# Three-valued weights of the second feed-forward made after the first attention, and the rows of two head groups loaded between the projection stores

**Profile.** How to read it: one execution, slowest core, us unless ns; L and a number is a source line. 1 busy time by engine, 2 the same in 40 slices (tenths; PEclk the granted TensorE clock), 3 DMA queues, 4 the chain that set the end, 5 groups by cost and what they waited for, 6 DMA issues and landing times. The chain is left out here.

```text
span 490.8 us, 9434 instructions; the slowest of 8 cores (484.2 to 490.8 us)
## 1 busy us (share of the span) xinstructions
PE 396.8 (81%) x3280; PEld 255.4 (52%) x3283; DVE 350.0 (71%) x1161; ACT 300.1 (61%) x582; POOL 177.6 (36%) x317
## 2 busy tenths in 40 slices
PE   0896968789989899898877477389999999999244
PEld 0583644445445554454446134287777777775113
DVE  3787967887898898977333766676566566664695
ACT  1375944988787887887412567416556555575374
POOL 7100076663845737303430043233435433331000
PEclk9975995999999999999977678979999999999657
DMA  8980365678500000000003000010000000000000
GB/s 183 335 197 2 84 159 60 68 177 187 89 1 3 2 1 2 1 1 2 1 30 90 1 0 0 1 54 1 3 1 0 2 2 1 0 2 1 1 1 32
DMA packets 65969, 21.84 MB, mean 45 GB/s; under 512 B 53939, under 2 KB 63562, under 8 KB 65922
## 3 DMA queue, kind: packets, MB, share of 16 engines
q1 hardware_dynamic: 64650, 19.77, 18.2%
q10 hardware_dynamic: 1272, 1.48, 1.4%
HBM read 17.76 MB, written 3.48 MB: 43 GB/s over the span
## 5 line engine op out<-in xcount | busy, mean ns | idle before, releaser
L1114 ACT ACTIVATE heads_e<-heads_psB 128x512 f32<-128x512 f32 (+3 forms) x160 | 85.7, 559 | 24.5 <-PE heads_psB L1287 22.9
L2143 ACT ACTIVATE attn_e<-attn_masked_scores,attn_negm 128x709 f32<-128x709 f32 (+5 forms) x96 | 58.4, 610 | 47.8 <-DVE attn_negm L2190 47.6
L2190 DVE CUSTOM_DVE_ANT_0 attn_masked_scores<-attn_psS,attn_mask 128x709 f32<-128x709 f32 (+5 forms) x96 | 49.4, 560 | 19.5 <-PE attn_psS L2283 9.1
L1287 PE MATMUL heads_psB<-heads_qT,heads_kT 98*128 98x197 bf16 (+2 forms) x320 | 56.5, 265 | 8.2 <-ACT heads_e L1114 8.1
L1166 DVE CUSTOM_DVE_ANT_0 heads_masked<-heads_psA,raw_mask 128x454 bf16<-128x454 f32 (+3 forms) x128 | 50.7, 424 | 13.0 <-PE heads_psA L1276 12.7
L1276 PE MATMUL heads_psA<-heads_kT,heads_qT 96*128 96x454 bf16 (+6 forms) x256 | 56.2, 303 | 1.5 <-ACT heads_qT L1090 1.0
L1306 PE MATMUL heads_psO<-heads_e,heads_v 128*32 128x197 f32 (+5 forms) x640 | 49.9, 370 | 0.4 <-POOL heads_e L1060 0.4
L1161 DVE TENSOR_REDUCE heads_mpart<-heads_psA 128x1 f32<-128x512 f32 x64 | 41.4, 652 | 3.2 <-PE heads_psA L1276 3.1
L1060 POOL TENSOR_SCALAR_AFFINE_SELECT heads_e<-heads_e 128x512 f32<-128x512 f32 (+5 forms) x54 | 28.1, 559 | 37.3 <-ACT heads_e L1114 37.3
L1287 PEld LDWEIGHTS heads_psB<-heads_qT,heads_kT 98*128 98x128 bf16 x320 | 26.3, 98 | 27.2 <-ACT heads_qT L1094 10.4
L1276 PEld LDWEIGHTS heads_psA<-heads_kT,heads_qT 96*128 96x128 bf16 (+1 forms) x256 | 19.9, 103 | 29.5 <-DVE heads_mpart L1161 14.1
(11 more groups left out here) (391 smaller groups left out, 960.3 us busy)
## 6 DMA issues: line engine op xcount, KB each, us to landing
front_w<-in_L_ffn_w SPq DMA_DIRECT2D x2, 1024.0 KB, 14.5
q_scratch<-qkv_o SPq DMA_DIRECT2D x6, 256.0 KB, 2.2
raw_raw<-q_scratch SPq DMA_DIRECT2D x32, 48.0 KB, 3.0
front_w<-in_L_ffn_w_gate SPq DMA_DIRECT2D x1, 1024.0 KB, 12.7
front_w<-in_L_ffn_w_up SPq DMA_DIRECT2D x1, 1024.0 KB, 16.8
front_w<-in_L_ffn_w_down SPq DMA_DIRECT2D x1, 1024.0 KB, 16.1
all_wc<-in_L_attn_Wc SPq DMA_DIRECT2D x1, 1024.0 KB, 9.9
all_wq<-in_L_attn_Wq SPq DMA_DIRECT2D x2, 512.0 KB, 14.0
```

Source lines behind the costliest of these rows:

```text
L1114: act.activation(e[:, s, r, B_AT[u]:B_AT[u] + B_COLS[u]], psB[:, (r + u) % 2, 0:B_COLS[u]], ACT.Exp, scale=HD ** -0.5).then_inc(s_exp, 1)
L1287: last = pe.matmul(psB[:, (r + u) % 2, at:at + cols], kT[:, s, j * P:(j + 1) * P], qT[:, r, q0:q0 + cols], start=True, stop=True)
L2143: act.activation(e[0:rows, s, hh, E_AT[j]:E_AT[j] + w], masked[0:rows, u % 4, 0:w], ACT.Exp, bias=negm[0:rows, s, u:u + 1], scale=-1.0, ac ...
L2190: dve.tensor_tensor_reduce(masked[0:rows, u % 4, 0:w], psS[0:rows, b0:b0 + w], mask[0:rows, K_AT[j]:K_AT[j] + w], -1.0, 3e38, ALU.add, ALU ...
```

**Timings so far.**

| | us |
|---|---|
| median of 2 timed runs | 503.95 (494.69 to 513.21) |
| profiled execution | 492.53 |
| its span, slowest core | 490.8 |
| spans of the 8 cores | 484.2 to 490.8 |
| busy: PE, DVE, ACT, POOL | 396.8, 350.0, 300.1, 177.6 |

**Task.**

```python
h = tokens(x, text)                                   # 709 tokens of width 256 in each batch element
h = h + attn0(layernorm(h), Wqkv, Wproj, lambdas)     # differential attention, heads of width 16; projected by Wproj twice
h = h + ffn0(layernorm(h), w_gate, w_up, w_down)      # weights quantized to -1, 0, 1 times a scale
h = h + attn1(layernorm(h), Wq, Wk, Wv, Wc, ...)      # 16 heads of width 64
h = h + ffn1(layernorm(h), w1, w2, ...)               # weights quantized in the same way
# weight_quant(w): scale = 1 / max(mean(abs(w)), 1e-5); clip(round(w * scale), -1, 1) / scale
```

**Patch.**

- Of the second feed-forward's two matrices, nothing is done any more before `stage_heads`: their loads, sums of magnitudes, rounding, clipping and turning leave the embedding and `stage_qkv`.
- They are loaded during `stage_heads` into the places of the second attention's `Wv` and `Wc`, which are loaded in the first feed-forward instead. ScalarE sums the magnitudes after its last exponential; rounding, clipping, turning and copying go into `stage_proj`, where `z` has three PSUM banks in place of four.
- The keys and values of a tile are stored in one transfer. Group 0's queries and keys are loaded after the stores of the second tile in order, group 1's after those of the fourth, once the first two and three tiles' stores have landed; all values are loaded in `stage_heads`.
- VectorE does the first four steps of group 0's split behind the fourth tile, GpSimd the rest. In `stage_heads` only SyncE, and ScalarE before its first period, wait for the stores.

```diff
-                 (self.wc[:, :, :], a["L1_attn_Wc"].rearrange("(m p) n -> p m n", p=P))]
-        for w, n in ((self.wq, "L1_attn_Wq"), (self.wk, "L1_attn_Wk"), (self.wv, "L1_attn_Wv")):
+                 ]
+        for w, n in ((self.wq, "L1_attn_Wq"), (self.wk, "L1_attn_Wk")):
...
+    def load_values(self, sp):
+
+
+        a = self.a
+        for c in range(DC):
+            sp.dma_start(self.wv[:, c, :, :], a["L1_attn_Wv"][:, c * P:(c + 1) * P, :].rearrange("h p d -> p h d")).then_inc(self.s_values, 16)
+        sp.dma_start(self.wc[:, :, :], a["L1_attn_Wc"].rearrange("(m p) n -> p m n", p=P)).then_inc(self.s_values, 16)
+        sp.wait_ge(self.s_values, 16 * (DC + 1))
+
+    def load_late(self, sp):
+
+
+        for n, i in enumerate(LATE):
+            w = self.a[WEIGHTS[i]]
+            sp.dma_start(self.late[n].rearrange("p (c n) -> p c n", n=w.shape[1]), w.rearrange("(c p) n -> p c n", p=P)).then_inc(self.s_late[n], 16)
+        for n in range(2):
+            sp.wait_ge(self.s_late[n], 16)
...
-FFN_WEIGHTS = (GATE, UP, DOWN, W1, W2)
+FFN_WEIGHTS = (GATE, UP, DOWN)
+LATE = (W1, W2)
...
+    def split(self, eng, g, step, half=None):
+
 
         s, n = g % 2, 4 * g
-        eng.wait_ge(self.s_raw[g], 96)
+        eng.wait_ge(self.s_raw[g], 80 if g in LOAD_BEHIND else 96)
         zeros = lambda n: self.zero[:, :].unsqueeze(2).unsqueeze(3).to_broadcast([P, NT, n, HD])
         x = self.raw[:, g, :, 0:5, :]
         t1, t2 = [self.rest[:, i, :, :, :] for i in range(2)]
         part = lambda r, i: self.stack[:, s, :, r, i * HD:(i + 1) * HD]
         q, kk, both = slice(0, 4), slice(4, 5), slice(0, 5)
 
-        eng.tensor_tensor(part(both, 0), x, zeros(5), ALU.add).then_inc(step, 1)
-        eng.wait_ge(step, n + 1)
-        eng.tensor_tensor(t1, x, part(both, 0), ALU.subtract).then_inc(step, 1)
-        eng.wait_ge(step, n + 2)
-        eng.tensor_tensor(part(both, 3), t1, zeros(5), ALU.add).then_inc(step, 1)
-        eng.wait_ge(step, n + 3)
-        eng.tensor_tensor(t2, t1, part(both, 3), ALU.subtract).then_inc(step, 1)
+        if half != 1:
+            eng.tensor_tensor(part(both, 0), x, zeros(5), ALU.add).then_inc(step, 1)
+            eng.wait_ge(step, n + 1)
+            eng.tensor_tensor(t1, x, part(both, 0), ALU.subtract).then_inc(step, 1)
+            eng.wait_ge(step, n + 2)
+            eng.tensor_tensor(part(both, 3), t1, zeros(5), ALU.add).then_inc(step, 1)
+            eng.wait_ge(step, n + 3)
+            eng.tensor_tensor(t2, t1, part(both, 3), ALU.subtract).then_inc(step, 1)
+        if half == 0:
+            return
         eng.wait_ge(step, n + 4)
...
+SPLIT_BEHIND = 3
+
+LOAD_BEHIND = {0: 1, 1: 3}
+STORED_BEFORE = {0: 2, 1: 3}
+
+FIRST_STORES = TILES // 2
...
-                sizes(W1)
...
+def wide_jobs(i, dst):
+    return [(i, [(c, kc, c * P) for c in range(FC)], dst[:, kc, :]) for kc in range(DC)]
+
+
+def tall_jobs(i, dst):
+    return [(i, [(c, 4 * half + kc, kc * D + c * P) for kc in range(4) for c in range(DC)],
+             dst[:, 4 * half:4 * half + 4, :].rearrange("p a c -> p (a c)")) for half in range(2)]
...
-        order = [GATE, UP, W1, DOWN, W2]
-        SUMMED = [GATE, UP, DOWN, W1]
...
+        order = SUMMED = [GATE, UP, DOWN]
+        jobs = wide_jobs(GATE, k.gateT) + wide_jobs(UP, k.upT) + tall_jobs(DOWN, k.downT)
+        jobs_after = lambda t: [n for n in (2 * t - 2, 2 * t - 1) if 0 <= n < len(jobs)]
...
-                    sp.dma_start(k.qs[rows, :], o[:, t, 0:512]).then_inc(s_stored, 16)
-                    sp.dma_start(k.ks[rows, :], o[:, t, 512:640]).then_inc(s_stored, 16)
-                    sp.dma_start(k.vs[rows, :], o[:, t, 640:768]).then_inc(s_stored, 16)
-                    if t >= EARLY_TILES:
-                        continue
-
-                    sp.wait_ge(s_stored, 48 * (i + 1))
+                    sp.dma_start(k.qs[rows, :], o[:, t, 0:512]).then_inc(s_stored[i // FIRST_STORES], 16)
+                    sp.dma_start(k.kvs[:, rows, :].rearrange("two p n -> p two n"), o[:, t, 512:768].rearrange("p (two n) -> p two n", two=2)).then_inc(s_stored[i // FIRST_STORES], 16)
                     for g in range(GROUPS):
-                        if tiles_read(g) == t + 1:
-                            heads.load_group(sp, g)
+                        if LOAD_BEHIND.get(g) == i:
+                            sp.wait_ge(s_stored[0], 32 * STORED_BEFORE[g])
+                            heads.load_scores(sp, g)
 
             @block.gpsimd
             def _(pool):
                 heads.constants(pool)
-                heads.split(pool, 0, heads.s_step)
+                heads.split(pool, 0, heads.s_step, 1)
...
-                dve.wait_ge(front.s_w[W2], 16)
-                dve.tensor_reduce(front.asum[:, W2:W2 + 1], w[W2][:, :, :].rearrange("p c n -> p (c n)"), AX.X, ALU.add,
-                                  apply_absolute_value=True).then_inc(s_abs, 1)
...
+                    if i == SPLIT_BEHIND:
+                        dve.wait_ge(heads.s_init, 2)
+                        heads.split(dve, 0, heads.s_step, 0)
...
-                sp.wait_ge(front.s_stored, 48 * TILES)
+                for stored in front.s_stored:
+                    sp.wait_ge(stored, 32 * FIRST_STORES)
                 for g in range(GROUPS):
-                    if tiles_read(g) > EARLY_TILES:
-                        front.load_group(sp, g)
+                    if g not in LOAD_BEHIND:
+                        front.load_scores(sp, g)
+                    front.load_values(sp, g)
                 k.load_attn1(sp)
+                k.load_late(sp)
 
             @block.gpsimd
             def _(pool):
-                pool.wait_ge(front.s_stored, 48 * TILES)
...
+                for stored in front.s_stored:
+                    act.wait_ge(stored, 32 * FIRST_STORES)
                 for g in range(NG):
                     period(g)
 
+
+                for n, unread in enumerate((k.w1T, k.w2T)):
+                    act.wait_ge(k.s_late[n], 16)
+                    act.activation(unread[:, :, :].rearrange("p a b -> p (a b)"), k.late[n], ACT.Abs, accum_out=k.late_sum[:, n:n + 1]).then_inc(s_lsum, 1)
...
+                dve.wait_ge(s_ltot, 1)
+                for n, i in enumerate(LATE):
+                    rows, cols = k.a[WEIGHTS[i]].shape
+                    dve.tensor_scalar(k.unit[:, i:i + 1], psB[:, 0, n:n + 1], 1.0 / (rows * cols), QEPS, ALU.mult, ALU.max).then_inc(s_lunit, 1)
+                dve.wait_ge(s_lunit, 2)
+                dve.reciprocal(k.late_scale[:, :], k.unit[:, W1:W2 + 1])
...
+                pe.wait_ge(s_lsum, 2)
+                pe.matmul(psB[:, 0, 0:2], k.onesf[:, :], k.late_sum[:, :], start=True, stop=True).then_inc(s_ltot, 1)
...
+Z_BANK = [t % 3 for t in range(TILES)]
+LATE_BEHIND = (3, 5)
...
+                def clip_above(n):
+                    dve.wait_ge(s_lmag, n + 1)
+                    dve.tensor_scalar(k.late[n], k.late[n], -MAGIC, 1.0, ALU.add, ALU.min).then_inc(s_lmin, 1)
+
+                def clip_below(n):
+                    dve.wait_ge(s_lmin, n + 1)
+                    dve.tensor_scalar(tern[:, n, :], k.late[n], -1.0, None, ALU.max).then_inc(s_ltern, 1)
+
+                slot_masks()
                 for c in range(DC):
                     dve.wait_ge(s_Y, 2 * c + 1)
                     dve.tensor_copy(yT[:, c, 0:512], psY[:, 2 * c, :]).then_inc(s_yT[c], 1)
-                slot_masks()
+                    clip_below(0) if c else clip_above(0)
+                clip_above(1)
+                clip_below(1)
...
+                def round_up(n):
+                    act.activation(k.late[n], k.late[n], ACT.Identity, bias=k.late_magic[:, 0:1], scale=k.late_scale[:, n:n + 1]).then_inc(s_lmag, 1)
+
+                round_up(0)
                 for c in range(DC):
                     act.wait_ge(s_Y, 2 * c + 2)
                     act.activation(yT[:, c, 512:T], psY[:, 2 * c + 1, 0:T - 512], ACT.Copy).then_inc(s_yT[c], 1)
+                round_up(1)
+                for n in range(2):
+                    act.wait_ge(s_lt, n + 1)
+                    act.activation(jobs[n][2], psW[n], ACT.Copy).then_inc(s_lev, 1)
                 for t in range(TILES):
                     act.wait_ge(s_zt, t + 1)
-                    act.activation(zT[:, t, :], psT[:, t % 4, 0:D], ACT.Copy).then_inc(s_zT, 1)
+                    act.activation(zT[:, t, :], psT[:, Z_BANK[t], 0:D], ACT.Copy).then_inc(s_zT, 1)
+                    if t in LATE_BEHIND:
+                        n = 2 + LATE_BEHIND.index(t)
+                        act.wait_ge(s_lt, n + 1)
+                        act.activation(jobs[n][2], psW[n], ACT.Copy).then_inc(s_lev, 1)
...
+                def turn_late(n):
+                    pe.wait_ge(s_ltern, jobs[n][0] + 1)
+                    w = tern[:, jobs[n][0], :].rearrange("p (c n) -> p c n", c=DC if jobs[n][0] else FC)
+                    for row, col, at in jobs[n][1]:
```

(75 more changed lines are left out.)

5 lines of the change are left out of this document (removed).

**Effect.** New time over old: 0.9946, so faster.

The kernel after takes 491.47 us (median of 34 runs, 488.93 to 522.98) against 494.61 us (median of 33) for the kernel before on the same chips. The ratio is 0.9946, with a 95% interval of 0.9931 to 0.9961: 2.7 us faster (0.0054 x 494.6).

What follows compares the result with a forecast made beforehand. The hand-over from projections to first attention and the projection stage were taken to set the balance: -4.3 + 2 - 1 + 0.3 = -3 us on a profiled 492.5 us, so about 489.5 us, range 484.5 to 495.

Steps and rivals of the forecast that it cites:

- the sooner start of the heads: Hand-over from projections to first attention: last store issued at 68 us, TensorE starting at about 69 us, 4 us gained.
- SyncE's queue: Before the first attention: six stores and three value loads, about half a microsecond each, leave ahead of the last store.
- Giving the split's first steps to VectorE: Before the heads: VectorE takes four steps of group 0's split from GpSimd, part of the 4 us gained.
- The projection stage: Projection after the heads: the last two turn-and-copy jobs stand among z's tiles; 2 us charged.
- The clock won for z: Projection stage: TensorE no longer idles the whole 3.6 us wait, so z's first projections may run quicker, 1 us back.
- the load is hidden: First feed-forward: the values' load hides behind it; no time charged.
- The end of the heads: End of the first attention's heads: grows by 0.3 us for sums and scales.
- The 0.3 us from the embedding's end: End of the embedding, ahead of the projections: 0.3 us gained.

**Why the prediction was right, and where its steps missed.**

The prediction had 489.5 us with a range of 484.5 to 495, and 3 us gained: the time is 491.5 us, and 2.7 us were gained (ratio 0.9946, 0.9931 to 0.9961). Its base, the profiled 492.5 us, was a quick execution of a kernel whose median is 494.6 us. The largest term, the sooner start of the heads, was right in kind and nearly in size. That the total came so close is in part luck: two losses that it did not have, 1.1 us in the heads and 1.3 us in the first feed-forward, are together almost as large as the whole gain.

- **The main cause: the heads start 3.5 us sooner.** The prediction had 4 us. From the begin of the tiles' projection to the heads' first turn, the mean core took 30.8 us before and 27.3 us over four kernels that have both halves of the change (this one and three variants of it). It takes both. With the stores, row loads and split alone the start was at 30.9 us and the ratio 1.0002: VectorE clipped the last matrix behind its part of the split, and the heads started 0.68 us behind its copy of that matrix on all eight cores. With the two matrices moved away alone it was at 30.5 us and the ratio 1.001: the projections ended 1.3 us sooner (24.2 us behind the stage's begin instead of 25.5), but SyncE still issued its last store 29.6 us behind the stage's begin, against 29.7 us before. Of SyncE's queue the prediction took off six stores and three value loads; it was six stores and two value loads, one for each of the two groups.
- **Giving the split's first steps to VectorE gained nothing that can be seen.** The prediction named GpSimd's split beside SyncE's backlog and counted on VectorE to shorten it. With all of it put back on GpSimd the start stayed at 27.4 us. That step failed. The split then ended last on every core, 1.4 us behind the last store's issue on the mean core, and the heads started 0.35 us behind its end, which is no later than with VectorE's share (26.5 to 27.8 us in three kernels). GpSimd's first four steps took 6.1 to 6.9 us before because VectorE clipped the last matrix beside them (steps of 1.85 and 1.95 us instead of 0.99 and 1.08 us, and clippings of 1.74 and 1.89 us instead of 1.22 us); with that matrix gone they took 4.4 us by themselves. The Trainium skill, SBUF — State Buffer, in its section on who interferes with whom, states that VectorE, in a two-port mode, which a `tensor_scalar` such as this clipping can enter, contends with GpSimd for one pair of ports, and that the one that comes second waits until the other's instruction is done; by that rule, the trace agrees: on the slowest core the clippings and GpSimd's steps end in turn, at 66.20, 67.04, 68.12 and 69.07 us, each about as long after the one before as it takes alone.
- **What the sum left out: 1.1 us lost again in the heads.** From the heads' first turn to the last exponential it is 166.1 us before and 166.2 with the late weights alone, but 167.3 us with both halves. The loss lies in the first groups: from the turn of group 1's keys to that of group 2's it is 16.9 us before and 17.8 us after (mean of eight cores), and the later groups take 19.6 and 20.1 us in both. It comes with the other half of the change and not with the sooner start: with the stores, row loads, split and waits alone, whose heads start no sooner than before, the same stretch also takes 17.8 us and the heads 168.1 us (166.8 to 167.9 on seven cores, 172.2 on one), while the two kernels that move the matrices alone have 166.2 and 166.3 us, and three variants with both halves 167.1 to 167.5 us, also with the split back on GpSimd. In the rows the granted clock stays low longer: from the heads' start until it is full and stays so for 4 us it takes 14.5 us before and 14.9 us with the matrices moved alone, but 18.9 us with the other half alone and 19.0 us after (mean of eight cores; 16.9 to 19.4 us in three variants of it). The windows of core 0 before, whose heads start at 72.4 us, of core 2 after, whose heads start at 68.5 us, and of core 0 with the stores, row loads, split and waits alone, whose heads start at 73.4 us:

```profile
80.40:84.40 4.00, 3.92 (x18) 1.45 (x17) 4.00 (x19) 2.15 (x3) 0.97 (x5) 0.50 0.67 66
84.40:88.40 4.00, 4.00 (x34) 3.06 (x33) 2.52 (x14) 3.81 (x7) 2.56 (x3) 0.55 0.60 62
88.40:92.40 4.00, 3.29 (x35) 2.10 (x32) 3.87 (x14) 3.55 (x8) 3.84 (x7) 1.00 0.68 68
```

```profile
80.50:84.50 4.00, 3.78 (x28) 2.39 (x27) 2.19 (x13) 3.94 (x7) 2.97 (x3) 0.50 0.65 63
84.50:88.50 4.00, 4.00 (x34) 2.52 (x33) 3.32 (x12) 2.75 (x6) 3.84 (x9) 0.75 0.70 73
88.50:92.50 4.00, 3.15 (x32) 1.93 (x30) 3.97 (x19) 3.78 (x8) 0.34 (x2) 1.00 0.67 66
```

```profile
85.40:89.40 4.00, 3.77 (x27) 2.37 (x25) 2.11 (x13) 3.96 (x6) 2.63 (x3) 0.50 0.52 51
89.40:93.40 4.00, 4.00 (x23) 2.55 (x22) 3.28 (x11) 2.48 (x6) 3.84 (x7) 0.50 0.65 67
93.40:97.40 4.00, 3.46 (x33) 2.06 (x31) 3.48 (x15) 3.78 (x8) 0.70 (x4) 0.93 0.68 67
```

  Core 2 after starts 3.9 us sooner than core 0 before and has the full clock (2.4 GHz) back sooner by 2 us at most; core 0 with that half alone starts 1 us later than core 0 before and has it back between 5 and 6 us later. Until then TensorE, busy nearly throughout, has 0.50 of it, 1.2 GHz. The clock is not all of it: core 3 with that half alone has the full clock back after 13.2 us, and its heads still take 166.8 us. Which part of that half makes the loss stays open; no run takes them apart, except that it is not VectorE's share of the split. The Trainium skill, TensorE: Matmul & The Clock Gate, in its part on the clock gate, puts it as "the default state is throttled, and activity releases the throttle"; by that rule, the trace agrees in kind, as 0.50 comes first and 1.00 after activity.
- **The projection stage cost about 1.5 us**, where the prediction had 2 us. z to the root is 11.9 us in four kernels that turn w2 among z's tiles and 10.7 us in four that don't; 0.3 us more stands ahead of z (12.4 us as the mean of six kernels with late weights, 12.1 in the two without).
- **The clock won for z: 0.3 us.** The prediction gave 1 us back, since TensorE turns w1 in its wait. The first two groups of four matmuls on z took 3.9 us together before (mean of eight cores) and 3.6 us after; on five of the eight cores the first still took 2.07 or 2.08 us. That term was three times too large.
- **The first feed-forward is 1.3 us longer**, which the prediction did not see at all. It is 46.4 us in four kernels with w2's turns ahead of it and 45.1 us in four without, though none of its computing instructions differs. With the load of Wv and Wc taken out it stayed at 46.5 us, so the load is hidden, as predicted. What differs in the rows is where the granted clock is low: on core 0 it falls once in the middle of the stage before (44.2 us) and twice after (46.9 us), at the same mean of 0.86. That this is the cause is not shown by a run of its own, and w2's turns only make it more frequent: with w2 turned early as before and only stores, row loads, split and waits changed, three cores of eight took 46.7 us too.
- **The end of the heads** took 9.11 us instead of 9.09, where the prediction had 0.3 us more: the sums and scales fit behind the last exponential. The 0.3 us from the embedding's end can't be seen, as cores begin the next stage anywhere from 39.9 to 46.4 us.

**What stays open.** By the mean core's stages, 3.5 us gained stand against 1.1, 1.2, 1.3 and 0.3 us lost, which leaves nothing, and from the begin of the tiles' projection to the end the profiled mean core even took 0.8 us more (446.4 against 445.6 us); the time says 2.7 us. Two things fill the gap in part. The profile is one execution: over the 42 compared executions of the kernel before that were timed beside the variants, and not beside the kernel after, the median core of the eight spans 488.4 us on the mean, and over the 33 of the kernel after 487.0 us, 1.4 us less. And the slowest core, which is the time, lies 4.2 us above the median core before (492.5 us) and 2.7 us above it after (489.7 us). In the profile before, the slowest core and the next took 48.1 us for the first feed-forward where the other six took 44.2 us; after, all eight took 45.5 to 46.9 us. That the narrower spread comes from this was only argued; no run isolates it.

**What to carry to other kernels.**

A hand-over between stages is held by the last of several queues that end close together: here the stores' issue, the last weight's copy on VectorE, or the split on GpSimd. Shortening one moves the next into its place, so build the halves apart and read which queue ends last in each, and count the gain only when all are short. Build the halves apart for the losses too: the 1.1 us lost in the heads look like the price of the sooner start until the half that starts no sooner shows the same loss.

Work that is put among small matmuls, in stages where TensorE often waits, costs its own length and may shift where the clock is granted in the stage behind. Compare by stages over all cores of several kernels, since the mean span of one profile moved by 3 us between two kernels that differ by a hidden load.

**What was not expected of the hardware.**

- The full clock does not come back a fixed time after TensorE starts. Core 0 before starts the heads at 72.4 us and has the full clock by 88.4 us; core 2 after starts at 68.5 us and gets it between 84.5 and 88.5 us (0.75 in that window), with TensorE busy for 15.7 of the 16 us from 72.5 to 88.5 us. With the matrices left in their old place and only stores, row loads, split and waits changed, core 0 starts at 73.4 us and is at 0.50 until 93.4 us.
- The first feed-forward, with the same 156 matmuls, takes mostly a few distinct lengths on different cores: 44.2, about 45.5, 46.7 and 48.1 us. In the four kernels without w2's turns ahead of it 21 of 32 cores took 44.2 to 44.3 us; in the four with them none did.
- VectorE and GpSimd slowed each other where the clipping of a matrix met the split: 1.74 us instead of 1.22 us, and 1.85 us instead of 0.99 us, each ending about its own length behind the other.
